# Cross attention of a decoder layer: value products split in two, next first scores at the step's end, output copy first on ScalarE

### Which function is being tuned?

```python
q = (x @ Wq).reshape(b, n, N_HEADS, HEAD_DIM)
k, v = jnp.split(ctx @ Wkv, 2, axis=-1)
...
q = apply_axial_rope(q, pos_map)
k = apply_axial_rope(k, ctx_pos_map)
logits = jnp.einsum('bqhd,bkhd->bhqk', q, k) * scale
w = jax.nn.softmax(logits, axis=-1)
attn = jnp.einsum('bhqk,bkhd->bqhd', w, v)
attn = attn.reshape(b, n, N_HEADS * HEAD_DIM)
return attn @ Wout + bout
```

### Which lines change?

The value products of a step are issued in two halves, one for each 128 context rows: the first after the two first turned scores, the second between the third turned scores and the output transposes. The first scores of the next step are issued at the end of a step and no longer at the start of the next, which is the same place in TensorE's order. On ScalarE the output copy goes ahead of the exponentials of an odd step.

```diff
--- before.py
+++ after.py
@@ -2180,19 +2180,20 @@
                                      qs[0:ALL, s, b * T:(b + 1) * T], start=True, stop=True, skip_group_check=True)
                 last.then_inc(t_full[j % 2], 1)
 
-            def mix(n):
+            def mix(n, ck):
 
                 s, b = divmod(n, B)
-                for k in range(2):
-                    pe.wait_ge(expd[k], 2 * n + 2)
-                if b % 2 == 0 and n:
-                    pe.wait_ge(o_copied, n // 2)
-                for ck in range(NC):
-                    for j in range(HEADS):
-                        last = pe.matmul(mixed[32 * j:32 * j + XHD + 1, (b % 2) * T:(b % 2 + 1) * T],
-                                         v9[:, ck * B + b, HEADS * s + j, :], eT[n % 2][j][:, ck * T:(ck + 1) * T],
-                                         start=(ck == 0), stop=(ck == NC - 1), skip_group_check=True)
-                last.then_inc(mix_done, 1)
+                if ck == 0:
+                    for k in range(2):
+                        pe.wait_ge(expd[k], 2 * n + 2)
+                    if b % 2 == 0 and n:
+                        pe.wait_ge(o_copied, n // 2)
+                for j in range(HEADS):
+                    last = pe.matmul(mixed[32 * j:32 * j + XHD + 1, (b % 2) * T:(b % 2 + 1) * T],
+                                     v9[:, ck * B + b, HEADS * s + j, :], eT[n % 2][j][:, ck * T:(ck + 1) * T],
+                                     start=(ck == 0), stop=(ck == NC - 1), skip_group_check=True)
+                if ck == NC - 1:
+                    last.then_inc(mix_done, 1)
 
             def turn_outputs(pair, rows):
 
@@ -2202,28 +2203,32 @@
                     last = pe.transpose(misc[:, i * P:(i + 1) * P], oT[pair % 2][:, i * P:(i + 1) * P], K["ident"][:, :])
                 last.then_inc(o_turned, 1)
 
+            scores(0, 0)
             for n in range(STEPS + 5):
-                if n < STEPS:
-                    scores(n, 0)
-                if 0 <= n - 2 < STEPS:
+                score, maxima, turned_step, mix_step = n < STEPS, 0 <= n - 1 < STEPS, 0 <= n - 2 < STEPS, 0 <= n - 3 < STEPS
+                if turned_step:
                     turned_scores(n - 2, 0)
                     turned_scores(n - 2, 1)
-                if 0 <= n - 1 < STEPS:
+                if mix_step:
+                    mix(n - 3, 0)
+                if maxima:
                     if n - 1 >= 5:
                         pe.wait_ge(scaled, (n - 1 - 5) // 2 + 1)
                     turn_maxima(n - 1)
-                if n < STEPS:
+                if score:
                     scores(n, 1)
-                if 0 <= n - 2 < STEPS:
+                if turned_step:
                     turned_scores(n - 2, 2)
+                if mix_step:
+                    mix(n - 3, 1)
                 if finished(n):
                     if n > 5:
                         pe.wait_ge(scaled, (n - 5) // 2)
                     turn_outputs((n - 5) // 2, min(n, STEPS))
-                if 0 <= n - 2 < STEPS:
+                if turned_step:
                     turned_scores(n - 2, 3)
-                if 0 <= n - 3 < STEPS:
-                    mix(n - 3)
+                if n + 1 < STEPS:
+                    scores(n + 1, 0)
             pe.wait_ge(scaled, STEPS // 2)
 
             for m in range(NT):
@@ -2276,6 +2281,9 @@
                 act.activation(eT[n % 2][j][:, :], turned[j % 2][:, :], ACT.Exp).then_inc(expd[j % 2], 1)
 
             for n in range(STEPS + 5):
+                if finished(n):
+                    act.wait_ge(mix_done, n - 3)
+                    act.activation(oT[(n - 5) // 2 % 2][:, :], mixed[:, :], ACT.Copy).then_inc(o_copied, 1)
                 if 0 <= n - 2 < STEPS:
                     exponentials(n - 2, 0)
                     exponentials(n - 2, 1)
@@ -2284,9 +2292,6 @@
                     s, b = divmod(n - 1, B)
                     act.activation(qs[MAX:ALL, s, b * T:(b + 1) * T], misc[MAX:ALL, 0:T], ACT.Copy
                                    ).then_inc(row_ready, 1)
-                if finished(n):
-                    act.wait_ge(mix_done, n - 3)
-                    act.activation(oT[(n - 5) // 2 % 2][:, :], mixed[:, :], ACT.Copy).then_inc(o_copied, 1)
                 if 0 <= n - 2 < STEPS:
                     exponentials(n - 2, 2)
                     exponentials(n - 2, 3)
```

### What did one profiled run look like?

One profiled execution on the slowest core, in us unless ns is written; L12 is line 12 of the kernel. 1 busy time (PEld: TensorE's weight loads), 2 busy tenths in 40 slices (PEclk: granted clock), 3 DMA queues, 4 the chain that ended last, 5 costly groups with the idle time before them and its releaser, 6 DMA issues. The chain is left out here.

```text
span 2360.3 us, 36850 instructions
## 1 busy us (share of the span) xinstructions
PE 2068.6 (88%) x12852; PEld 1689.3 (72%) x12852; DVE 1521.5 (64%) x2700; ACT 1214.2 (51%) x2713; POOL 672.6 (28%) x405
## 2 busy tenths in 40 slices
PE   5699999999999999899999987579996999878867
PEld 3497788688788688688778777458884666646656
DVE  5747767757767856866866951565545666576753
ACT  4355665665565665665556545233333555435652
POOL 0314423423432433442442431100002333360010
PEclk9789999999999999999999999789997999979988
DMA  2112012012112101101101000021100111034010
GB/s 84 43 54 63 10 56 62 20 47 62 31 39 59 47 23 59 47 23 59 46 23 59 19 8 7 12 70 45 52 15 25 27 27 27 7 104 123 21 40 18
DMA packets 148525, 98.13 MB, mean 42 GB/s; under 512 B 86068, under 2 KB 123958, under 8 KB 148344
## 3 DMA queue, kind: packets, MB, share of 16 engines
q1 hardware_dynamic: 148344, 95.81, 14.3%
HBM read 84.10 MB, written 11.67 MB: 41 GB/s over the span
## 5 line engine op out<-in xcount | busy, mean ns | idle before, releaser
L753 ACT ACTIVATE d_padded<-d_f 64x256 f32<-64x256 f32 x512 | 194.2, 379 | 229.9 <-PE d_f L585 219.0
L786 ACT ACTIVATE d_KX<-d_y 128x512 f32<-128x512 f32 x256 | 152.9, 597 | 151.1 <-PE d_y L647 151.1
L1120 POOL TENSOR_TENSOR d_fb<-d_fb,k_minus_half 128x8 f32<-128x8 f32 x32 | 53.7, 1679 | 521.6 <-DVE d_fb L979 521.6
L609 PE MATMUL d_f<-a_w_z,k_xnT 128*128 128x256 f32 x512 | 120.0, 389 | 17.4 <-ACT d_z L766 12.8
L609 PEld LDWEIGHTS d_f<-a_w_z,k_xnT 128*128 128x128 f32 x512 | 96.0, 192 | 47.7 <-ACT d_z L766 18.4
L1138 POOL TENSOR_TENSOR d_at<-d_E,d_KX 128x512 f32<-128x512 f32 x64 | 121.7, 1932 | 4.9 <-DVE d_KX L1006 4.9
L1036 DVE TENSOR_TENSOR d_prod<-d_inv,d_prob 128x1 f32<-128x1 f32 (+14 forms) x240 | 113.2, 472 | 11.4 <-DMA d_prob<-scr_d 3.6
L585 PE MATMUL d_f<-a_w_v,d_quarters 128*128 128x512 f32 x256 | 116.8, 600 | 0.0
L1057 DVE TENSOR_TENSOR d_nLT<-d_w,d_z 128x512 f32<-128x512 f32 x32 | 22.1, 692 | 146.8 <-PE d_w L640 146.4
L631 PE MATMUL d_w<-d_w_out,d_ogT 128*128 128x256 f32 x512 | 116.3, 386 | 0.5
L631 PEld LDWEIGHTS d_w<-d_w_out,d_ogT 128*128 128x128 f32 x512 | 97.9, 194 | 15.2 <-issue 2.2
(11 more groups left out here) (431 smaller groups left out, 5832.5 us busy)
## 6 DMA issues: line engine op xcount, KB each, us to landing
d_g_row<-g_rows SPq DMA_DIRECT2D x32, 512.0 KB, 4.6
a_w_k<-W_qkvz SPq DMA_DIRECT2D x16, 512.0 KB, 5.1
a_w_q<-W_qkvz SPq DMA_DIRECT2D x16, 512.0 KB, 5.9
a_w_v<-W_qkvz SPq DMA_DIRECT2D x16, 512.0 KB, 7.0
a_w_z<-W_qkvz SPq DMA_DIRECT2D x16, 256.0 KB, 3.5
d_w_out<-W_out SPq DMA_DIRECT2D x16, 256.0 KB, 2.8
y_km<-scr_s SPq DMA_DIRECT2D x32, 96.0 KB
f_w<-W1T SPq DMA_DIRECT2D x22, 128.0 KB, 2.3
```

The costliest lines, as they stand in the source:

```text
L609: last = pe.matmul(front.bank(s, f)[:, i * 256:(i + 1) * 256], xnT[:, k, columns(2 * j + i)], w_in[3][:, k, :], start=(k == 0), stop=(k == ...
L753: last = act.activation(padded[j % NCB][64 * half:64 * (half + 1), 2 * (f % 2) + i, TAPS - 1:], front.bank(s, f)[64 * i:64 * (i + 1), half ...
L786: act.activation(out[:, :], ybank[a][:, :], ACT.Copy).then_inc(y_read[a], 1)
```

### How fast was the old version?

| | |
|---|---|
| time, median of 3 runs | 2357.02 us (2355.5 to 2357.17) |
| the profiled execution, its time | 2362.02 us |
| its span | 2360.3 us |
| mean granted TensorE clock | 0.946 |
| TensorE busy, share of the span | 88% |
| VectorE, ScalarE, GpSimd busy | 64%, 51%, 28% |
| loop of the cross attention | about 2115 to 2266 us of the span |
| 2122 to 2253 us (131 us): TensorE, VectorE, ScalarE busy | 112.4, 93.0, 82.9 us |

### What happened to the run time?

The kernel needs nearly the same time, 0.22% less.

| | before | after |
|---|---|---|
| time, median of 17 runs each | 2356.10 us (2350.81 to 2363.78) | 2350.29 us (2346.77 to 2355.62) |
| ratio, 95% interval | | 0.9978 (0.9969 to 0.9987) |
| profiled execution, its time | 2362.02 us | 2351.30 us |
| its span | 2360.3 us | 2349.6 us |
| first score of the loop | 2115.28 us | 2109.56 us |

The kernel is faster by 0.22%, about 5.2 us (the two medians alone lie 5.8 us apart; a ratio in this text is estimated from all the runs and can differ from the quotient of two medians by up to 0.1%). The two profiled executions lie 10.7 us apart, but 5.7 us of that had arisen before the loop, in code that is the same; 4.5 us lie in the loop.

What follows compares the result with a forecast made beforehand. TensorE was taken to set the pace in the cross attention's head loop; -1.42 + 0.60 + 0.40 + 0.06 = -0.36 us a pair, over 16 pairs -5.8 us, gave 2351.0 us, range 2340 to 2358.

Steps and rivals of the forecast that it cites:

- The two waits that would go: TensorE idle before the odd step's output transposes (1.23 us) and the even step's last turned scores (0.19): 1.42 us a pair gained.
- The price of the second entry: Splitting the value products costs 0.18 us for entering narrow products again plus 0.12 for halves: 0.30 us a step, 0.60 a pair.
- The wait for the last exponential: At the next step's scores, TensorE wants the bank before the last exponential ends: 0.2 us a step, 0.4 a pair lost.
- The odd step's wait for the copy: In an odd step the value products wait for the output copy on ScalarE, about 0.06 us more.
- The sum: Net change for a pair of steps in the head loop: -1.42 + 0.60 + 0.40 + 0.06 = -0.36 us.
- The number of pairs: 16 pairs of steps in the head loop, giving -5.8 us in all.
- The other side: Leaving value products twice drains TensorE 0.3 us more each step: pair grows 0.24 us, about 2361 us; chance of slower 0.15.

### Why was the prediction right?

The kernel was forecast to go from 2357.02 to 2351.0 us and measured 2350.29 us against 2356.10 us, 0.22% faster. The cause of the gain is the place of the output copy on ScalarE. Moved alone, with the value products left whole, it made the kernel 0.44% faster (medians 2344.89 and 2357.38 us) and shortened each pair of steps from 8.57 to 7.99 us. The other half of the change, as it was made, adds no gain to that: with the copy first and the whole value products between the third turned scores and the transposes a pair took 7.51 us, and cutting them in two, with the first half ahead of the maxima, brought it back to 8.15. Added up in this order, the net is 0.58 us for the copy and 0.48 us for the earlier value products, less 0.64 us for the split: 0.42 us a pair. The mechanism of the forecast held; that its time came out within 1 us is in part luck, as the last points show.

Point by point:

- **The two waits that would go**, 1.23 us before the transposes and 0.19 us before the last turned scores: right. The trace after has neither; the 0.43 us still shown before the transposes is the end of the value products. The forecast gave the removal to both parts of the change together. With the copy moved alone the transposes were still idle 0.65 us, until the maxima row had left the bank that they share, and the early value products cover this. So the forecast's whole 1.42 us needed the earlier products as well. With both halves kept and the copy put behind the first two exponentials, the transposes had no wait either, but the first half had taken it over.
- **The price of the second entry** into the narrow products, forecast 0.30 us a step: right. It is 0.18 to 0.20 us for entering (0.43 us from the load of the second turned scores to that of the value products, where two such loads take 0.23 to 0.25) and 0.12 us for two halves of 0.55 us against 0.98 us whole. Between the runs with whole and with halved products the pair differed by 0.64 us: 0.26 us in the even step (3.54 to 3.80) and 0.38 us in the odd one (3.97 to 4.35), where the copy adds its wait. The Trainium skill, "TensorEngine Tiling (Array Packing)", section "Key Properties", says that a change of tiling mode drains TensorE. The trace agrees in that a change has a price, the 0.18 to 0.20 us above, and the split doubled the changes; that a drain is the mechanism was not tested by itself. (The 0.43 us of idle load time behind each narrow group is no measure of it, as the products themselves still run in it.)
- **The wait for the last exponential**, forecast 0.2 us a step: right and slightly small. It shows as 0.17 us of idle load time at the second turned scores, and as 0.49 us between the loads of the first and the second turned scores, where 0.25 is usual. With both halves kept and the second put at the step's end, it vanished, and the pair fell by 0.55 us, to 7.60: nearly the 7.51 us of the whole products. The whole products in their early place have this wait and one entry, the halves with the second at the end have two entries and no wait; the change paid for both, and for the wait in the next point.
- **The odd step's wait for the copy**, forecast 0.06 us: it came, at twice the size, 0.12 us (0.55 us from the second turned scores to the value products, 0.43 in the even step). With the copy two exponentials later this wait was 1.46 us of idle time and the kernel 0.72% slower than before the change.
- **The sum**, forecast 0.36 us a pair: measured 0.42.
- **The number of pairs**, forecast 16, was too large, and by luck this offset the error of the pair. From the sixth step (the first with an output copy) to the last with scores, the pipeline runs full for 13 pairs. Twelve gave 5.0 us together and the one with the late keys 0.6. The filling of the pipeline took 0.6 us longer than before and the end, from the last step with scores to the last copy, 0.45 us longer (13.53 against 13.08). 5.6 less 1.05 makes the 4.5 us by which the loop got shorter in the traces. For the filling the traces point to the clock. Counted from the first score, the granted clock stayed at 0.50 for about 16 us in the kernel before and 20 us in the kernel after, so that the last step of the filling took 3.57 us before and 4.95 after. The filling took 18.9 us in the trace where the clock rose after about 13 us, 21.0 to 21.5 in the three where it rose after 16, and 21.6 and 21.8 in the two where it rose after 20. No run tests this by itself, and why the end is longer is open.
- **The other side**, a further 0.3 us for each step: did not happen. The trace gives 0.26 us in the even step and no more.

Not settled: the keys' wait in the longest pair (8.63 to 14.57 us for the pair) varied between the traces, and no run tells whether the faster loop changes it.

### What carries over to other kernels?

When several parts of a change meet at one wait, price each part alone: here one moved copy gave 0.58 us a pair and the products moved whole 0.48 more, while cutting them in two, which looked like the copy's partner, gave 0.64 us back. Where a result lies ready and its consumer waits for a copy, look for earlier idle time on the copying engine: the copy took 0.60 us and fitted into 0.97 us in which ScalarE had waited for scores. Count each entry into narrow products as a cost (about 0.3 us a step here): keep them in one place, or place the halves so that they remove a wait worth as much, as with the second half at the step's end (7.60 us a pair with two entries, 7.51 with one). And count only the steps of the regular part, as the filling and the end pay otherwise.

### What did the runs show of the hardware?

Eight value products of 9 columns in four groups take 0.98 us at full clock and two sets of four take 0.55 us each, and the load of the next full product starts only 0.43 us after the last narrow load in either case. In the kernel with the copy behind two exponentials TensorE's loads stood idle for 1.46 us in every pair. Of the 13 pairs with a full pipeline ten show no fall of the clock; three took 10.82 to 10.86 us against 9.36, and in each of them the granted clock fell to 0.50, the 1.2 GHz level, in the one shown right after a stretch of 2 us in which the engine was busy for 0.98. The time before the loop, in the same code, ended between 2105.99 and 2115.28 us in the six traces, a spread of more than the whole effect of the change; only distances inside the loop show its size in one trace.
